# Key stacks copied in two halves of the heads, weights put in order by ScalarE, and a new order of all work

**Profile.** The page is one execution under the profiler, slowest core; times in us unless marked ns, Lnnn a source line. Parts: engine busy times, 40 slices in busy tenths (PEclk is TensorE's granted clock), DMA queues, the critical chain, the costliest instruction groups (busy, mean ns, idle before and its releaser), DMA issues.

```text
span 441.2 us, 12452 instructions
## 1 busy us (share of the span) xinstructions
PE 409.0 (93%) x4421; PEld 307.1 (70%) x4421; DVE 264.1 (60%) x697; ACT 237.3 (54%) x542; POOL 225.9 (51%) x383
## 2 busy tenths in 40 slices
...
GB/s 229 196 209 250 246 208 133 205 55 131 107 157 133 129 167 92 139 43 72 100 151 148 34 128 57 111 118 85 196 46 3 147 28 2 22 104 57 24 25 24
DMA packets 68719, 49.79 MB, mean 113 GB/s; under 512 B 32174, under 2 KB 65368, under 8 KB 68648
## 3 DMA queue, kind: packets, MB, share of 16 engines
...
...
## 4 chain that ended last, share of the span: by engine, by line
PE 74%; SPq 6%; DVE 6%; DMA 5%; issue 3%; POOL 3%; ACT 1%; ACTq 0%; DVEq 0%; POOLq 0%
PE bank L640 10%; PE bank L620 10%; PE bank L529 8%; PE bank L585 8%; PE bank L540 8%; PE bank L687 6%; PE bank L677 6%; SPq L1327 5%; PE bank L561 5%; PE bank L666 4%; DVE nmax L963 3%; DMA q_stack<-nm_t 2%; PE bank L654 2%; PE bank L518 2%; PE bank L572 2%
## 5 line engine op out<-in xcount | busy, mean ns | idle before, releaser
L963 DVE TENSOR_REDUCE nmax<-bank 112x1 f32<-112x375 f32 x256 | 119.3, 538 | 11.4 <-PE bank L585 11.0
L757 ACT ACTIVATE prob<-bank 125x448 f32<-125x448 f32 (+1 forms) x168 | 86.0, 547 | 28.7 <-PE bank L620 27.1
L585 PE MATMUL bank<-k_stack,q_stack 96*128 96x375 bf16 x256 | 60.6, 322 | 5.0 <-issue 1.8
L620 PE MATMUL bank<-q_stack,k_stack 99*128 99x112 bf16 x768 | 59.8, 213 | 1.9 <-DMA q_stack<-nm_t 1.1
L620 PEld LDWEIGHTS bank<-q_stack,k_stack 99*128 99x128 bf16 x768 | 44.8, 98 | 19.2 <-issue 7.2
L1153 POOL TENSOR_SCALAR x_veps<-x_mv 112x1 f32<-112x1 f32 x32 | 7.4, 231 | 72.4 <-DVE x_mv L956 71.5
L1159 POOL TENSOR_SCALAR x_norm<-x_tokens,x_mv,x_rstd 112x256 f32<-112x256 f32 x32 | 39.5, 1235 | 6.9 <-PE bank L549 3.6
L640 PE MATMUL bank<-prob,v_tokens 125*17 125x112 f32 x1136 | 39.3, 261 | 0.0
L585 PEld LDWEIGHTS bank<-k_stack,q_stack 96*128 96x128 bf16 x256 | 22.7, 97 | 21.2 <-issue 12.4
L1165 POOL CAST k_parts<-k_rest 128x375 bf16<-128x375 f32 x32 | 16.0, 499 | 40.2 <-DVE k_rest L993 40.1
L993 DVE SCALAR_TENSOR_TENSOR k_rest<-bank,bias_channels,k_parts 128x375 f32<-128x375 f32 x32 | 19.2, 604 | 28.0 <-ACT k_parts L795 27.9
...
## 6 DMA issues: line engine op xcount, KB each, us to landing
...
x_tokens<-in_x_dram SPq DMA_DIRECT2D x1, 672.0 KB, 10.3
```

Source lines behind the costliest of these rows:

```text
L585: last = pe.matmul(bank[:, 0:L], sh.q[0:DEEP, slot, k * T:k * T + P], sh.k_st[CI[i] % N_KST][0:DEEP, k, 0:L], start=True, stop=True)
L620: last = pe.matmul(sh.score_t[n % 2][:, j * T:(j + 1) * T], stored, sh.q[:, POS[i] % N_Q, h * T:(h + 1) * T], start=True, stop=True)
L757: act.activation(sh.prob[n % N_PROB][0:rows, :], sh.score_t[n % 2][0:rows, 0:GH * T], ACT.Exp, scale=SCALE).then_inc(sg.exp_done, 1)
L963: dve.tensor_reduce(nmax[:, k:k + 1], bank[0:T, 0:L], AX_X, ALU.max, negate=True).then_inc(free, 1)
```

**Old kernel.**

- Median of 3 runs: 445.24 us
- Profiled execution: 443.11 us, span 441.2 us
- TensorE busy: 409.0 us (93%)
- VectorE busy: 264.1 us (60%)
- ScalarE busy: 237.3 us (54%)
- GpSimd busy: 225.9 us (51%)
- DMA moved: 49.79 MB, 68719 packets
- Chain that ended last: TensorE 74%, SyncE's queue 6%, VectorE 6%, DMA 5%

**Task.**

```python
# block 0: cross attention to the context (8 x 375 x 256)
xq, xkv = ada_ln(x, t), ada_ln(ctx, t)          # scale and bias from silu(t) @ W_ss + b_ss
q = xq @ Wq + bq;  k, v = split(xkv @ Wkv + bkv)
x = x + softmax(q @ k.T / sqrt(16)) @ v @ Wp + bp
# block 1: m = silu(cond) @ ada_w + ada_b gives shifts, scales and gates
h = layernorm(x) * (1 + scale_msa) + shift_msa
x = x + (self_attention(h) @ self_o_w + self_o_b) * gate_msa
h = layernorm(x) * g + b
q = h @ q_w + q_b;  k, v = split(ctx @ kv_w + kv_b)
x = x + softmax(q @ k.T / sqrt(16)) @ v @ cross_o_w + cross_o_b
h = layernorm(x) * (1 + scale_mlp) + shift_mlp
x = x + (gelu(h @ mlp_w1 + mlp_b1) @ mlp_w2 + mlp_b2) * gate_mlp
```

**Patch.** Each attention's key stack is copied in two parts, one for each half of the heads (every second head), as soon as that half has been split; each part has a semaphore, and a first-score matmul waits for that of its head's half. The copies of weights into the order of dimensions go from GpSimd to ScalarE. The gate loads of the first slots wait for the stored gates each, and all lists of orders are new; the sequence of attentions starts with 1, 2, 0 in place of 0, 1, 3. The lists are shown by their beginnings.

```diff
-SEQ = [0, 1, 3, 2, 8, 4, 9, 10, 5, 11, 6, 16, 12, 7, 17, 14, 13, 18, 15, 22, 19, 20, 21, 23]
+SEQ = [1, 2, 0, 9, 3, 8, 10, 4, 5, 11, 16, 17, 6, 12, 7, 13, 18, 14, 15, 19, 20, 22, 21, 23]
 PE_ORDER = """
-H0@0 G0@1 M0@2 J0@3 G1@4 T0@5 T0.1@0 K0@2 K0.1@1 M1@3 V0@4 J1@5 V0.1@0 X0@2 X1@1 T1@3 Q0@5 Q1@4 T1.1@0 X3@2 K1@1
-K1.1@3 V1@5 Q3@4 X2@0 V1.1@2 T3@1 T3.1@3 T2@5 X4@4 T2.1@0 B0@2 F0@1 F0.1@3 F0.2@5 F0.3@0 Q2@2 F0.4@4 F0.5@1 F0.6@3
+H0@0 G0@1 M0@2 J0@3 G1@4 T1@5 T1.1@0 K1@2 K1.1@1 M1@3 V1@4 J1@5 V1.1@0 X1@2 T2@3 Q1@1 T2.1@5 X0@4 K2@0 K2.1@2 V2@3
+V2.1@1 T3@5 T3.1@4 X2@0 Q0@2 Q2@3 F1@1 F1.1@5 F1.2@0 F1.3@2 F1.4@4 F1.5@3 T0@1 X3@5 T0.1@0 F1.6@1 F1.7@2 F1.8@4 F1.9@5
...
 ACT_ORDER = """
-H0 G0 G1 T0 T0.1 K0 K0.1 V0 V0.1 X0 X1 T1 Q0 Q1 T1.1 X3 K1 K1.1 V1 Q3 X2 V1.1 T3 T3.1 T2 T2.1 X4 Q2 V3 K3 K3.1 V3.1 m0
+H0 G0 t0 t1 G1 T1 T1.1 K1 K1.1 V1 V1.1 X1 T2 Q1 T2.1 X0 t2 K2 K2.1 V2 t3 V2.1 T3 X2 Q0 T3.1 Q2 t4 T0 X3 T0.1 K0 K0.1
...
 POOL_ORDER = """
-t0 R0 t1 r0 L1 L0 w0 K0 R1 K0.1 L3 L2 Q0 R3 R2 L4 Q1 R4 b3 Q3 K1 K1.1 Q2 b0 w1 t2 K3 R6 R5 K3.1 b1 b2 t3 K2 b4 t4 o0
+R1 r0 w0 L1 K1 R2 K1.1 L0 R3 Q1 L2 K2 K2.1 R0 L3 Q0 Q2 o0 R4 w1 b1 b0 b2 K0 K0.1 b3 K3 L9 K3.1 w2 R5 b9 Q9 Z9 Q3 K4 R6
...
 SP_ORDER = """
-l0 c0 l2 h0 l3 l19 l1 c1 o1 o2 o3 h3 l4 l20 c3 c2 l5 l10 l12 K0 l21 l7 c4 l22 Q0 l13 c5 c6 Q1 l14 Q3 K1 l6 l8 Q2 c16
+l0 c1 l2 h0 l3 l19 l1 c2 o2 o3 o1 h3 l4 l20 c0 c3 l5 K1 l10 K1.1 l21 l12 c4 l7 Q1 l13 K2 K2.1 l14 l22 Q0 Q2 l6 l8 K0
...
-    sg.k_in = [sems.new(f"k_in{s}") for s in range(N_KST)]
+    sg.k_in = [[sems.new(f"k_in{s}_{n}") for n in range(CH)] for s in range(N_KST)]
...
-            pe.wait_ge(sg.k_in[CI[i] % N_KST], 16 * NTERM * (CI[i] // N_KST + 1))
+            pe.wait_ge(sg.k_in[CI[i] % N_KST][k % CH], 16 * NTERM * (CI[i] // N_KST + 1))
...
+    def stage_ordered(n):
+        act.wait_ge(sg.w_in[STAGED[n]], 16)
+        to = (sh.wkv[0][:, :, 0:C], sh.wq[0], sh.wq[1][:, :, 0:2 * C], sh.wkv[2][:, :, 0:C], sh.wq[2][:, :, :])[n]
+        for c in range(CH):
+            out, source = by_dimension(to[:, c, :], sh.stage[n][:, c, :])
+            last = act.activation(out, source, ACT.Copy)
+        last.then_inc(sg.staged, 1)
...
-                act.wait_ge(sg.k_in[o % N_KST], 16 * NTERM * (o // N_KST + 1))
+                act.wait_ge(sg.k_in[o % N_KST][n], 16 * NTERM * (o // N_KST + 1))
...
-    def stage_ordered(n):
-        pool.wait_ge(sg.w_in[STAGED[n]], 16)
-        to = (sh.wkv[0][:, :, 0:C], sh.wq[0], sh.wq[1][:, :, 0:2 * C], sh.wkv[2][:, :, 0:C], sh.wq[2][:, :, :])[n]
-        for c in range(CH):
-            out, source = by_dimension(to[:, c, :], sh.stage[n][:, c, :])
-            last = pool.tensor_copy(out, source)
-        last.then_inc(sg.staged, 1)
...
-    def load_keys(i):
+    def load_keys(i, n):
+
         ci = CI[i]
...
-        sp.wait_ge(sg.split_done, max(POOL_NO["K", i, n] for n in range(CH)) + 1)
+        sp.wait_ge(sg.split_done, POOL_NO["K", i, n] + 1)
         for t, w in enumerate(TERMS_K):
-            sp.dma_start(sh.k_st[ci % N_KST][t:DEEP:NTERM, :, 0:L], sh.kp[ci % 2][:, w, :, :]).then_inc(sg.k_in[ci % N_KST], 16)
+            sp.dma_start(sh.k_st[ci % N_KST][t:DEEP:NTERM, n::CH, 0:L], sh.kp[ci % 2][:, w, n, :]).then_inc(sg.k_in[ci % N_KST][n], 16)
...
-        if k == 0:
+        if k < N_GATE:
             sp.wait_ge(sg.gate_dram, 32)
```

More of the change, by code:

```diff
@@ L40 @@
 N_KST, N_V, N_Q, N_SELF, N_PROB, N_XT, N_CTX, N_GATE, N_BANK = 4, 3, 5, 3, 8, 3, 3, 2, 6
-SEQ = [0, 1, 3, 2, 8, 4, 9, 10, 5, 11, 6, 16, 12, 7, 17, 14, 13, 18, 15, 22, 19, 20, 21, 23]
-LN_ORDER = [0, 1, 3, 2, 8, 4, 9, 10, 5, 11, 6, 16, 12, 7, 17, 24, 14, 13, 18, 25, 15, 22, 19, 26, 20, 21, 30, 23, 27, 28, 29, 31]
+SEQ = [1, 2, 0, 9, 3, 8, 10, 4, 5, 11, 16, 17, 6, 12, 7, 13, 18, 14, 15, 19, 20, 22, 21, 23]
+LN_ORDER = [1, 2, 0, 9, 3, 8, 10, 4, 5, 11, 16, 17, 6, 12, 24, 7, 25, 13, 18, 14, 15, 19, 26, 20, 22, 21, 27, 23, 28, 30, 29, 31]
 def cross(i):
@@ L60 @@
 PE_ORDER = """
-H0@0 G0@1 M0@2 J0@3 G1@4 T0@5 T0.1@0 K0@2 K0.1@1 M1@3 V0@4 J1@5 V0.1@0 X0@2 X1@1 T1@3 Q0@5 Q1@4 T1.1@0 X3@2 K1@1
-K1.1@3 V1@5 Q3@4 X2@0 V1.1@2 T3@1 T3.1@3 T2@5 X4@4 T2.1@0 B0@2 F0@1 F0.1@3 F0.2@5 F0.3@0 Q2@2 F0.4@4 F0.5@1 F0.6@3
-F0.7@5 F0.8@2 F0.9@0 F0.10@4 F0.11@1 F0.12@3 F0.13@5 F0.14@2 F0.15@0 V3@4 K3@1 K3.1@3 V3.1@5 N0@2 A1@0 A0@4 T4@1
-T4.1@5 J2@3 S0 S0.1 S0.2 K2@2 P0@1 S0.3 S0.4 F1@4 F1.1@5 F1.2@0 F1.3@3 S0.5 F1.4@2 F1.5@4 S0.6 F1.6@5 P0.1 S0.7 S0.8
-F1.7@0 F1.8@3 F1.9@2 F1.10@4 S0.9 F1.11@5 P0.2 S0.10 S0.11 F1.12@0 F1.13@3 F1.14@2 F1.15@4 K2.1@5 P0.3 K4@0 N1@3 10@2
@@ new lines @@
+V2.1@1 T3@5 T3.1@4 X2@0 Q0@2 Q2@3 F1@1 F1.1@5 F1.2@0 F1.3@2 F1.4@4 F1.5@3 T0@1 X3@5 T0.1@0 F1.6@1 F1.7@2 F1.8@4 F1.9@5
+F1.10@3 F1.11@0 K0@1 K0.1@2 F1.12@4 F1.13@5 F1.14@3 F1.15@0 B0@4 V0@5 V0.1@3 N1@0 A0@4 A1@1 J2@5 K3@2 F2@3 F2.1@0
+F2.2@4 F2.3@1 F2.4@5 F2.5@3 S1 S1.1 F2.6@0 F2.7@2 S1.2 F2.8@4 S1.3 F2.9@1 S1.4 P1@5 S1.5 S1.6 F2.10@3 F2.11@0 F2.12@2
+F2.13@4 S1.7 P1.1 S1.8 S1.9 F2.14@1 F2.15@3 F0@0 F0.1@2 S1.10 P1.2 S1.11 F0.2@4 F0.3@1 F0.4@3 F0.5@0 F0.6@2 P1.3
+F0.7@4 F0.8@1 F0.9@3 F0.10@5 11@0 F0.11@2 F0.12@4 21@0 F0.13@1 F0.14@0 31@3 F0.15@5 K3.1@2 V3@4 V3.1@3 X9@1 N2@0 B1@5
@@ new lines @@
+T4@2 Z9@4 Q9@3 N0@1 W9@0 T4.1@5 S2 S2.1 T5@2 T5.1@4 B2@3 S2.2 S2.3 Q3@1 S2.4 S2.5 P2@0 S2.6 S2.7 P2.1 S2.8 S2.9 K4@2
+S2.10 S2.11 P2.2 K4.1@3 S0 S0.1 P2.3 F9@4 S0.2 F9.1@1 S0.3 F9.2@5 12@2 S0.4 P0@3 S0.5 S0.6 22@0 F9.3@4 K5@1 S0.7 S0.8
+P0.1 32@5 S0.9 S0.10 P0.2 S0.11 N9@2 F3@0 F3.1@4 F3.2@1 F3.3@5 P0.3 F3.4@2 F3.5@0 F3.6@4 F3.7@1 F3.8@3 10@5 X10@2
+F3.9@0 S9 S9.1 20@5 F3.10@2 F3.11@4 S9.2 F3.12@1 30@5 S9.3 F3.13@3 F3.14@0 F3.15@2 P9@4 P9.1 W10@5 19@1 K5.1@4 29@3
+X8@0 V4@5 Q8@2 39@1 W8@3 V4.1@0 T16@4 T16.1@5 Z8@2 Q10@1 X5@3 N3@0 K16@4 X4@5 K16.1@2 V5@1 S3 S3.1 Z10@0 S3.2 V5.1@3
@@ new lines @@
+T17@5 T17.1@4 S3.3 S3.4 P3@1 K17@2 S3.5 S3.6 F8@0 F8.1@3 F8.2@5 F8.3@4 S3.7 P3.1 S3.8 S3.9 Q5@2 S3.10 S3.11 P3.2 Q4@0
+P3.3 N8@3 K17.1@5 13@4 F10@2 F10.1@0 F10.2@3 F10.3@1 23@4 V16@2 33@4 S8 S8.1 V16.1@0 S8.2 P8@3 S8.3 N10@1 F4@5 F4.1@2
+F4.2@4 F4.3@0 P8.1 F4.4@1 F4.5@5 X11@2 F4.6@4 18@3 F4.7@0 F4.8@1 Q11@2 S10 S10.1 28@5 F4.9@3 F4.10@4 F4.11@2 F4.12@0
+S10.2 F4.13@1 38@5 S10.3 P10@3 F4.14@4 F4.15@2 P10.1 Z11@0 110@1 W11@4 X17@3 T6@2 N4@5 T6.1@0 F5@4 210@1 F5.1@5 F5.2@3
+Q17@2 F5.3@4 310@5 K6@1 X16@3 S4 S4.1 K6.1@0 S4.2 S4.3 F5.4@4 Q16@2 S4.4 P4@5 S4.5 F5.5@1 S4.6 F5.6@3 F5.7@4 F5.8@0
@@ new lines @@
+S4.7 P4.1 S4.8 S4.9 F5.9@2 F5.10@1 F5.11@3 F5.12@4 S4.10 P4.2 S4.11 F5.13@0 F5.14@2 F5.15@1 F11@3 F11.1@4 P4.3 F11.2@0
+F11.3@2 V17@1 X6@5 N5@3 14@4 V17.1@0 T7@1 24@2 T7.1@3 Q6@5 34@4 S5 S5.1 N11@0 K7@1 S5.2 S5.3 F16@2 F16.1@3 F16.2@5
+F16.3@4 F16.4@0 S5.4 F16.5@2 S5.5 F16.6@3 X12@5 S5.6 F16.7@4 S5.7 F16.8@0 F16.9@5 Q12@2 S5.8 S5.9 Z12@3 F16.10@4
+F16.11@0 F16.12@5 F16.13@2 F16.14@1 F16.15@3 K7.1@4 W12@0 P5@5 P5.1 F17@2 S5.10 N16@1 P5.2 S5.11 X7@3 F6@4 F6.1@0
+F6.2@2 F6.3@1 S11 P5.3 Q7@4 15@0 F6.4@3 F6.5@2 F6.6@1 F6.7@5 F6.8@4 S11.1 25@0 S11.2 F6.9@3 S11.3 P11@2 S16 F6.10@0
@@ new lines @@
+S16.1 P11.1 S16.2 F6.11@1 S16.3 F6.12@5 111@4 S16.4 F6.13@3 F6.14@0 S16.5 F6.15@2 P16@1 S16.6 S16.7 F17.1@5 F17.2@4
+F17.3@3 F17.4@0 S16.8 F17.5@2 F17.6@5 S16.9 P16.1 S16.10 S16.11 F17.7@4 F17.8@3 F17.9@0 F17.10@2 P16.2 F17.11@5
+F17.12@4 F17.13@3 P16.3 F17.14@0 F17.15@2 V6@5 V6.1@4 V7@1 N17@3 V7.1@0 F12@2 F12.1@5 F12.2@4 F12.3@3 N6@1 35@0 211@2
+116@5 F7@1 F7.1@4 S17 S17.1 311@3 216@2 S17.2 S17.3 F7.2@5 F7.3@1 F7.4@4 F7.5@0 S17.4 P17@2 S17.5 S17.6 F7.6@3 F7.7@5
+F7.8@1 F7.9@4 S17.7 P17.1 S17.8 S17.9 F7.10@0 F7.11@3 F7.12@5 F7.13@1 S17.10 P17.2 S17.11 S6 F7.14@4 F7.15@0 316@3
@@ new lines @@
+S6.1 S6.2 P17.3 S6.3 T18@5 S6.4 117@1 S6.5 N12@4 X13@0 S6.6 P6@3 217@2 S6.7 S6.8 P6.1 N7@5 317@1 S6.9 S6.10 Q13@4 P6.2
+S6.11 S12 T18.1@2 Z13@5 S12.1 S12.2 K18@0 S12.3 S7 K18.1@1 S7.1 S7.2 P6.3 P12@4 P12.1 16@2 S7.3 W13@5 26@0 112@1 S7.4
+S7.5 P7@3 S7.6 36@4 212@2 S7.7 S7.8 P7.1 312@5 S7.9 S7.10 P7.2 S7.11 F13@0 X14@1 F13.1@4 F13.2@2 F13.3@5 P7.3 Q14@0
+17@1 V18@4 N13@2 27@3 V18.1@5 37@0 X24@1 T19@2 T19.1@4 T20@3 T20.1@5 W14@0 K19@1 X25@2 K19.1@4 V19@3 X18@5 V19.1@0
+T22@2 T22.1@1 Q18@4 X19@3 K20@5 K20.1@0 X15@2 S13 S13.1 V20@1 Q15@4 W15@3 P13@5 Z14@0 K22@2 F18@1 F18.1@4 F18.2@3
@@ new lines @@
+F18.3@0 S13.2 S13.3 F18.4@1 F18.5@4 F18.6@3 P13.1 F18.7@0 F18.8@1 F18.9@4 F18.10@5 F18.11@3 F18.12@0 F18.13@1 F18.14@4
+F18.15@5 Z15@3 X20@0 Q19@1 K22.1@4 N18@3 113@5 V20.1@2 T21@0 213@1 T21.1@3 F14@5 F14.1@4 F14.2@2 F14.3@0 313@1 S18
+S18.1 K21@3 S18.2 S18.3 Q20@5 S18.4 P18@4 S18.5 N14@2 S18.6 F19@0 F19.1@1 F19.2@5 S18.7 P18.1 S18.8 F19.3@3 F19.4@2
+F19.5@0 S18.9 F19.6@1 F19.7@5 S18.10 P18.2 S18.11 S14 F19.8@3 F19.9@2 F19.10@0 F19.11@1 S14.1 P18.3 S14.2 S14.3 P14@5
+118@3 F19.12@2 P14.1 F19.13@0 F19.14@1 218@4 F19.15@3 114@2 318@5 F15@0 F15.1@4 F15.2@1 214@3 F15.3@2 K21.1@5 314@3
@@ new lines @@
+X21@0 V22@4 X26@1 V22.1@2 T23@0 F20@3 N15@5 F20.1@4 F20.2@1 F20.3@2 F20.4@0 F20.5@3 F20.6@5 F20.7@4 F20.8@1 X22@2
+F20.9@0 F20.10@3 F20.11@2 Q22@5 S15 S15.1 F20.12@4 F20.13@1 F20.14@0 F20.15@5 T23.1@3 S15.2 Q21@2 P15@4 S15.3 K23@3
```

(29 more changed lines are left out.)

86 lines of the change are left out of this document (54 added, 32 removed).

**Outcome.** New time over old: 1.0676, so slower.

The changed kernel takes 473.41 us (median of 3 runs, 472.34 to 476.57), against 445.24 us. The ratio is 1.0676, with a 95% interval of 1.0541 to 1.0811: it is 28 us slower. The ratio is worked out from the fast runs alone, without the slow one of 450.93 us before, and so lies a little above 473.41 / 445.24. The profiled execution took 472.34 us, with a span of 470.6 us.

What follows compares the result with a forecast made beforehand. The prediction took TensorE to bound the kernel in the body, leaving only gaps at the front: 1.2 us, 1 to 1.8 us and 1 to 2 us, summed as 3 to 5 us, giving 441 us, range 433 to 447.

Steps and rivals of the forecast that it cites:

- nothing in the body: In the body, TensorE works 49.77 of 50 us from 200 to 250 us, so no gain was counted there.
- the strongest way to slower: SyncE's queue: 96 more key-stack issues, 60 us, delay queries and maxima; TensorE waits in the body: 450 us.
- 1 to 1.8 us from half of the heads: Front, before the first score matmul: 1.85 us wait, read as for the key stack, shrinks by 1 to 1.8 us.
- 1.2 us from the weight copies: Front, chain at 11 us: two weight copies leave GpSimd for ScalarE, which has room, winning 1.2 us.
- 1 to 2 us from the new order: Front, first maxima's copy into the query stack, 4.30 us: less GpSimd copying and more work ahead win 1 to 2 us.

**Why the prediction was wrong.**

The prediction was 441 us, in a range of 433 to 447; the kernel took 473.4 us.

**The main cause: SyncE's queue.** Copying each key stack in two halves doubles 96 issues to 192, and an issue takes 0.60 us of SyncE's queue for a half and 0.63 us for a whole. SyncE issues in the order of its list, and the same queue carries the copies of queries and of self keys, without which no first score can start. With whole copies put back into the changed kernel and all else kept, it took 453.9 us, 19.5 us less. With the split put alone into the kernel before, it took 466.6 us against 444.4 us. Of the chain of work that ended last, SyncE's queue had 4% with whole copies in the changed kernel and 13% with halves, and in the kernel before 6% and 11%. And the time of issuing is enough to cost this much: whole copies with 13 small DMAs of 512 bytes ahead of each, which take 3.82 us of the queue like six halves, took 481.1 us, though no key transfer was halved; with 6 of them, 1.77 us of the queue, it took 462.0 us. So for the 16 cross attentions 16 x 1.77 = 28 us of added issuing cost 8.0 us, and 16 x 3.82 = 61 us cost 27.2 us. TensorE's idle time in the body rises with the added issuing, in both orders:

| | Time, us | TensorE idle from 100 to 400 us |
|---|---|---|
| Kernel before | 444.4 | 6.5 |
| Changed kernel with whole copies | 453.9 | 11.0 |
| The same with 6 small DMAs ahead of each | 462.0 | 18.6 |
| The same with 13 small DMAs ahead of each | 481.1 | 28.1 |
| Changed kernel (halves) | 473.4 | 23.6 |
| Kernel before with halves | 466.6 | 19.6 |

No run issued the halves from another engine's queue.

**The step that failed: "nothing in the body".** The prediction read that TensorE worked 49.77 of 50 us and took this to mean that nothing upstream could matter there. A busy engine says that its inputs came in time, not how much time was left. How little was left can be seen in the queue's own timeline, which the prediction did not use. In the kernel before, in the front (start, length, issues):

```profile
33.61 3.79 SPq L1327 DMA_DIRECT2D q_stack<-job_part  x6
37.44 0.59 SPq L1260 DMA_DIRECT2D late_space<-in_L_xcond_ada_w_dram  x1
38.08 1.71 SPq L1288 DMA_DIRECT2D ctx_tokens<-in_ctx_dram  x4
39.83 3.83 SPq L1327 DMA_DIRECT2D q_stack<-job_part  x6
43.70 0.59 SPq L1260 DMA_DIRECT2D late_space<-in_L_xcond_ada_w_dram  x1
44.34 3.77 SPq L1327 DMA_DIRECT2D q_stack<-job_part  x6
48.15 3.94 SPq L1308 DMA_DIRECT2D k_stack<-k_parts  x6
52.14 0.63 SPq L1252 DMA_DIRECT2D wqkv<-in_L_xcond_qkv_w_dram  x1
```

Each of these rows begins 0.04 to 0.05 us after the one before it ends: here there is no gap to issue 3.8 us more for each key stack. The queue isn't full throughout: the issues' durations add up to 251 us of the 441 before and 307 us of the 471 after, and from 100 to 400 us to 177 us before and 204 after. But a queue with gaps can still delay a copy that is needed at once. In the changed kernel twelve issues in a row, of queries and self keys, stood between a split on GpSimd at 87.25 us and a first score at 97.57 us; whatever is issued just ahead of such copies holds them up by its length. How much of the added issuing fell into such places was not taken apart. From 100 to 400 us TensorE stood idle for 23.6 us, where it had been 6.5 us.

**The rival that was right.** The prediction named this mechanism as the strongest way to slower, with 60 us of added issuing, and gave it 450 us, which is still within 2%; slower by over 2% had a chance of 0.05. The mechanism was right and the size was not: of some 60 us of added issuing, 19.5 us reached the end in the changed kernel and 22.3 us in the kernel before, not 5. One detail was wrong too: the copies of the maxima, which the prediction placed in this queue, are issued by ScalarE; it is the queries and the self keys that came late.

**"1 to 1.8 us from half of the heads".** The wait of 1.85 us ahead of the first score matmul was read as the wait for the key stack. It was for the queries: in the kernel before they were issued from 33.61 to 37.40 us and the last of their copies landed at 39.9 us, when the matmul started (39.96 us), while the key stack had landed by 33 us. In the changed kernel with whole copies the wait was 6.5 us, and with the queries moved ahead of some loads in the queue it was 0.2 us, with the keys' copies untouched. A half stack that lands earlier cannot shorten a wait for queries.

**"1.2 us from the weight copies".** With ScalarE's weight copies alone in the kernel before, it took 443.5 us, ratio 0.999 (0.9955 to 1.0026). The copies did leave the chain of the first 15 us, and the first matmul of the key projection there started at 14.4 us in place of 15.3. Whether some of that reached the end can't be told: a gain of 1.2 us lies inside the interval.

**"1 to 2 us from the new order".** This was counted on the first copy of maxima into the query stack, 4.30 us in the chain. In the changed kernel it took 3.1 us from its issue to the matmul that needs it, but it was issued at 57.9 us in place of 54.4. With whole copies, the changed kernel took 453.9 us, 9.5 us more than the kernel before; that is the new orders with the rest of the change, and the weight copies alone cost nothing that could be seen in the old orders. With the queries issued earlier the longest single wait, 6.5 us ahead of the first score matmul, went down to 0.2 us, but others took its place and the kernel took 455.4 us. What in the new orders costs the 9.5 us is open. They were placed for copies in halves, but that this is the reason was not tried.

**What came on top.** Of the 29 us between the two profiled spans (470.6 and 441.2 us), TensorE's idle time accounts for 21 us (53.4 against 32.2 us). The other 8 us are busy time for the same matmuls. The granted clock was at its lower level, 1.2 GHz, while TensorE was busy for 31 us, against 7 us before, and there a first-score matmul took 517 ns in place of 322. That the waits brought the clock down is likely for the longest such stretch, which began inside the wait of 8.2 us ahead of the first score, and was not tried apart.

The Trainium skill says in "DMA: Bandwidth & Descriptors", section "Rules for kernel authors", that many small transfers should be coalesced into one large one. The runs here agree in direction: the split of 187.5 KB copies into 93.8 KB made the kernel before 5% slower. The cost here lay in the issuing, though; each half landed sooner than a whole copy (2.2 against 4.0 us).
